# The last group's FFN in two halves of 256 columns, evictions on two engines, two stores

### What does this kernel compute?

```python
x = x + _conv_bn(x, dw0_w, dw0_s, dw0_b, groups=C)
x = x + _ffn(x, f0_w1, f0_s1, f0_b1, f0_w2, f0_s2, f0_b2)
x = x + _windowed_attn(x, wq, wkv, pos, scale_p, dwc_w, dwc_b, proj_w, proj_b)
x = x + _conv_bn(x, dw1_w, dw1_s, dw1_b, groups=C)
x = x + _ffn(x, f1_w1, f1_s1, f1_b1, f1_w2, f1_s2, f1_b2)
```

### What was edited?

The FFN of step 15 is no longer done in tiles of 512 columns but in two halves of 256 (j = 0, 1). The first products go to banks 1 and 2 for j = 0 and 3 and 4 for j = 1, the second products to banks 0 and 5. Of each half ScalarE evicts a = 0 and VectorE a = 1, with a semaphore each. VectorE adds bias and `x1` for each half, and SyncE stores each half by itself, so that there are nine stores.

```diff
+        half_a, half_b = sem("half_a"), sem("half_b")
+        FINAL = 2 * NG - 1
+        HALF_H = ((1, 2), (3, 4))
+        HALF_F = (0, 5)
+
+        def half_of(tile, j):
+            return tile[:, PX * j:PX * j + PX]
...
-            for g in range(3, NG):
+            for g in range(3, NG - 1):
                 store(g)
-            eng.wait_ge(stored, 16 * NG)
+            for j in range(GP):
+                eng.wait_ge(res_ready, FINAL + 1 + j)
+                eng.dma_start(out_v[NG - 1][:, j], half_of(y[:, NG - 1, :], j)).then_inc(stored, 16)
+            eng.wait_ge(stored, 16 * (NG + 1))
...
-            for m in range(LAST + AHEAD + 2, 2 * NG):
+            for m in range(LAST + AHEAD + 2, FINAL):
                 hidden(m)
+            eng.wait_ge(f_ps, FINAL - 1)
+            for j in range(GP):
+                eng.wait_ge(h_ps, 2 * FINAL + 2 * j + 1)
+                eng.activation(half_of(hid[:, FINAL % 2, 0, :], j), bank(HALF_H[j][0])[:, 0:PX], ACT.Relu,
+                               bias=ff("f1b1")).then_inc(half_a, 1)
...
+            def ffn1_half(j):
+
+                if j == 0:
+                    eng.wait_ge(x1_ready, FINAL + 1)
+                    eng.wait_ge(h_ready, 2 * FINAL)
+                else:
+                    eng.wait_ge(x3_ready, NG)
+                for a in range(2):
+                    p = slice(64 * a, 64 * a + 64)
+                    eng.matmul(bank(HALF_H[j][a])[:, 0:PX], w1t[p, 1, :], half_of(x1[p, FINAL % 2, :], j),
+                               start=True, stop=True).then_inc(h_ps, 1)
+
+            def ffn2_half(j):
+
+                if j == 1:
+                    eng.wait_ge(res_ready, 13)
+                for a in range(2):
+                    eng.wait_ge((half_a, half_b)[a], j + 1)
+                    last = eng.matmul(bank(HALF_F[j])[64 * a:64 * a + 64, 0:PX], w2t[:, 1, :],
+                                      half_of(hid[:, FINAL % 2, a, :], j), start=True, stop=True)
+                last.then_inc(f_ps, 1)
...
-            for m in range(12, 2 * NG - 1):
+            for m in range(12, FINAL):
                 conv(m + 1)
                 ffn2(m)
-                ffn1(m + 1)
-            ffn2(2 * NG - 1)
+                if m + 1 < FINAL:
+                    ffn1(m + 1)
+            ffn1_half(0)
+            ffn1_half(1)
+            ffn2_half(0)
+            ffn2_half(1)
...
             residual(14)
-            residual(15)
+            eng.wait_ge(f_ps, FINAL - 1)
+            for j in range(GP):
+                eng.wait_ge(h_ps, 2 * FINAL + 2 * j + 2)
+                eng.tensor_scalar(half_of(hid[:, FINAL % 2, 1, :], j), bank(HALF_H[j][1])[:, 0:PX], ff("f1b1"), 0.0,
+                                  ALU.add, ALU.max).then_inc(half_b, 1)
+            eng.wait_ge(x1_ready, FINAL + 1)
+            for j in range(GP):
+                eng.wait_ge(f_ps, FINAL + 1 + j)
+                eng.scalar_tensor_tensor(half_of(y[:, NG - 1, :], j), bank(HALF_F[j])[:, 0:PX], ff("f1b2"),
+                                         half_of(x1[:, FINAL % 2, :], j), ALU.add, ALU.add).then_inc(res_ready, 1)
```

### What does the profiler show before the change?

How to read it: one execution, slowest core, us unless ns; L and a number is a source line. 1 busy time by engine, 2 the same in 40 slices (tenths; PEclk the granted TensorE clock), 3 DMA queues, 4 the chain that set the end, 5 groups by cost and what they waited for, 6 DMA issues and landing times.

```text
span 194.5 us, 4782 instructions
## 1 busy us (share of the span) xinstructions
PE 179.6 (92%) x1970; PEld 99.3 (51%) x1970; DVE 139.6 (72%) x253; ACT 93.6 (48%) x148; POOL 36.8 (19%) x78
## 2 busy tenths in 40 slices
PE   7989996999999999999999999999999999899783
PEld 6424451447546645973485376457448845533120
DVE  3746896697799999147889699699787193557831
ACT  1464544394294296519715842851874315312410
POOL 1000044009008007200440170071044000000000
PEclk9999999999999999999999999999999999999999
DMA  5999734933000000000260171054026106894922
GB/s 147 242 261 244 167 75 117 234 89 71 0 2 3 0 3 0 3 0 3 77 152 3 61 168 58 0 164 119 3 67 159 57 22 174 224 221 106 243 101 92
DMA packets 15093, 19.13 MB, mean 98 GB/s; under 512 B 2160, under 2 KB 10608, under 8 KB 15072
## 3 DMA queue, kind: packets, MB, share of 16 engines
q1 hardware_dynamic: 13312, 16.80, 35.6%
q10 hardware_dynamic: 1760, 2.04, 3.7%
HBM read 14.50 MB, written 4.33 MB: 97 GB/s over the span
## 4 chain that ended last, share of the span: by engine, by line
PE 74%; DVE 11%; ACT 4%; issue 4%; DMA 4%; SPq 0%; POOL 0%; DVEq 0%; POOLq 0%
PE ps L498 16%; PE ps L633 9%; PE ps L522 9%; PE ps L585 6%; PE ps L539 4%; PE ps L687 4%; PE ps L516 3%; PE ps L693 3%; PE ps L650 3%; PE ps L604 3%; PE ps L589 3%; DMA xr<-x_out 3%; PE ps L543 2%; DVE x L890 2%; PE ps L490 2%
## 5 line engine op out<-in xcount | busy, mean ns | idle before, releaser
L328 POOL TENSOR_SCALAR vmt<-vbot,cst 128x128 f32<-128x128 f32 x48 | 19.6, 428 | 110.8 <-ACT vbot L360 110.8
L498 PE MATMUL ps<-xr,dwst 96*32 96x480 f32 (+1 forms) x288 | 32.1, 579 | 0.3 <-DVE x L778 0.3
L352 ACT ACTIVATE hid<-ps,fst 128x512 f32<-128x512 f32 x32 | 20.3, 687 | 22.1 <-PE ps L516 22.1
L390 ACT ACTIVATE kv<-ps,cst 128x288 f32<-128x288 f32 x32 | 19.9, 789 | 6.2 <-PE ps L589 6.2
L522 PE MATMUL ps<-hid,w2t 128*64 128x512 f32 x64 | 21.1, 616 | 1.5 <-ACT hid L352 1.5
L367 ACT ACTIVATE sq<-tqk 128x1280 f32<-128x1280 f32 x8 | 10.2, 1270 | 24.1 <-DVE tqk L806 23.5
L516 PE MATMUL ps<-x,w1t 64*128 64x512 f32 x64 | 18.1, 640 | 2.6 <-ACT x L344 1.7
L633 PEld LDWEIGHTS ps<-qt,kv 64*64 64x64 f32 x576 | 17.4, 135 | 4.9 <-issue 4.8
L498 PEld LDWEIGHTS ps<-xr,dwst 96*32 96x32 f32 x288 | 8.3, 109 | 21.0 <-issue 21.0
L633 PE MATMUL ps<-qt,kv 64*64 64x14 f32 (+2 forms) x576 | 18.1, 210 | 0.0
L318 POOL TENSOR_SCALAR vmb<-vband,cst 128x512 f32<-128x512 f32 x24 | 16.8, 716 | 0.0
(11 more groups left out here) (113 smaller groups left out, 266.0 us busy)
## 6 DMA issues: line engine op xcount, KB each, us to landing
xr<-x_out SPq DMA_DIRECT2D x16, 264.0 KB, 4.8
xr<-in_x SPq DMA_DIRECT2D x16, 240.0 KB, 5.3
xr<-x_out SPq DMA_DIRECT2D x8, 272.0 KB, 3.5
xr<-in_x SPq DMA_DIRECT2D x8, 256.0 KB, 4.5
out<-y SPq DMA_DIRECT2D x8, 256.0 KB, 2.2
x_out<-x SPq DMA_DIRECT2D x5, 272.0 KB, 2.1
x_out<-x ACTq DMA_DIRECT2D x3, 272.0 KB, 3.1
tband<-in_matrix ACTq DMA_DIRECT2D x1, 784.0 KB, 6.3
```

The lines of the kernel that those rows point to most:

```text
L328: last = eng.tensor_scalar(vmt[:, w, :, :], vbot[:, g, :, :], cc("win_bot")[:, w:w + 1], 0.0, ALU.mult, ALU.add)
L352: eng.activation(hid[:, m % 2, a, :], bank(P_H + a), ACT.Relu, bias=ff(f"f{s}b1")).then_inc(h_ready, 1)
L390: last = eng.activation(kv[:, :, :].rearrange("p (k s) c -> p k (s c)", k=3)[:, :, h:384:NH], src[:, :, h:384:NH], ACT.Copy, scale=cc("hea ...
L498: last = eng.matmul(dst[:, :, max(-dx, 0):HW - max(dx, 0)], dwst[:, s, tile % 2, dx + 1, :], taps_of(m, tile, dx), start=(dx == 0), stop=( ...
```

### How long did it take before?

| what | value |
|---|---|
| time, median of 3 (lowest, highest) | 196.05 us (195.78, 196.54) |
| the profiled execution's own time | 196.44 us |
| its span | 194.5 us |
| TensorE matmuls busy | 179.6 us (92%) |
| VectorE busy | 139.6 us (72%) |
| ScalarE busy | 93.6 us (48%) |
| granted TensorE clock | full in all 40 slices |
| stores of the output | 8, of 256 KB each, 2.2 us from issue to landing (median) |

### What was expected?

The prediction took a serial chain of whole 512-column tiles to bound the program's last four microseconds. Its terms summed as 196.05 - 1.4 (chain) - 0.25 (store) + 0.1 (waits) = 194.5 us, range 193.8 to 195.4.

### Faster or slower?

Change in run time: -1.0%.

| what | before | after |
|---|---|---|
| time, median of 4 (lowest, highest) | 196.12 us (195.78, 196.54) | 194.17 us (193.84, 194.23) |
| ratio to before, 95% interval | | 0.9896 (0.9874 to 0.9918) |
| the profiled execution's own time, span | 196.44 us, 194.5 us | 194.23 us, 192.4 us |

A forecast was written before the change was run, and what follows sets the result against it.

The forecast's parts named there:

- a serial chain bounds the end: Last four microseconds: nothing overlaps, and each step waits for the whole 512-column tile of the one before.
- The chain gets shorter by 1.4 us by halving and dividing: Step 15's FFN to the last sum: with halves, the sums end at 190.0 and 190.5, 1.4 us before 191.91.
- The price of a half: Step 15: an eviction or sum of 256 columns takes 0.42 to 0.45 us, from 0.68 and 0.75.
- The first half's first product: TensorE, step 15: a half's product takes, with some overlap, about 0.65 us instead of 1.1.
- the forecast's own steps: Last FFN: first product starts at 187.57, second half's evictions end about 189.3, second products near 189.55 and 190.0.
- VectorE is free just in time: First half's evictions: VectorE, busy with group 6's residual until 188.44, finishes at about 188.87, ScalarE at 188.65.
- The smaller last store: Program's end: the second store moves 128 KB instead of 256 KB, 0.2 to 0.3 us less.
- The feared crowding of two stores: Last stores on one queue: second pays 0.4 us more issue, lands after 5.1 us; 198.05 us; slower had chance 0.04.
- the first store's issue: Last group's stores: an issue takes 0.4 us, is over before the second half's sum ends, and costs nothing.
- The 0.1 us set aside for extra waits: Last FFN: small waits and two extra issues of matmuls and evictions add about 0.1 us.

### Why was the prediction right?

The main cause of the measured gain is that the last group's FFN (step 15) no longer passes whole tiles from engine to engine. From its first product to the end of its last sum it takes 3.02 us in the trace of the changed kernel and 4.34 us in that of before, 1.32 us less. The last store adds 0.40 us: from the last sum to the end of the span it takes 2.19 us instead of 2.59. Together that is 1.72 us, inside the 1.6 to 2.5 us that the times allow, and it carries most of the 1.95 us between the medians.

- **That a serial chain bounds the end** was right. With its three parts together (halves of 256 columns, evictions divided over ScalarE and VectorE, the last store in two) the traces of before and after differ by 1.72 us in this stretch, and the times by 1.95. The 180 us between the first convolution and the last group's FFN were the same within 0.4 us (180.06 to 180.42) in eight profiles of the two kernels and their variants, so nothing was given back there.
- **The chain gets shorter by 1.4 us by halving and dividing.** It was 1.32 us. The two parts were not priced apart in the prediction; the runs did it. The halves alone, all evictions on ScalarE and one store, took 195.31 us beside 196.09, and the chain took 3.58 us: 0.76 us saved. The dividing alone, with full tiles, saved 0.40 us in the trace and nothing that the times could show (196.18 us, ratio 0.997 to 1.0027). On top of the halves it saved 0.56 us, from 3.58 to 3.02, more than alone. With full tiles it takes one eviction out of the chain and lets VectorE's, of 0.75 us, end it. With halves, ScalarE's four evictions of 1.57 us in a row are what draws out the second product, to 1.74 us instead of 1.15.
- **The price of a half** was taken too low for one and about right for two in a row. An eviction or a sum of 256 columns was put at 0.42 to 0.45 us and took 0.47 to 0.48, but two in a row took 0.84 us on ScalarE and 0.88 on VectorE. The first half's first product was put at 0.65 us and released ScalarE after 0.75. Neither cost the chain anything up to the evictions: the last of them ended 1.73 us after the chain's start (188.92 - 187.19), as in the forecast's own steps (189.3 - 187.57). The missing 0.09 us of the chain's gain comes after that. The last second product ended 2.47 us after the start instead of 2.43, and the last sum ended 0.55 us behind it instead of 0.50: it began at 189.73, when VectorE was still in the first half's sum, and took 0.48 us. For the sums, 0.75 us at 512 columns and 0.48 at 256 split into about 0.21 us that do not shrink and 1.05 ns a column. The Trainium skill, page "VectorE: DVE Perf Modes", section "The TRN2 errata — SBUF-src ops pay a fixed extra latency per instruction", has 120 cycles and, where no faster mode applies, one cycle a column at 0.96 GHz for a source in PSUM, so 0.39 us for 256 columns, an estimate by the page. The slope agrees with this trace (1.05 ns against the page's 1.04), the fixed part is larger here (0.21 us against 0.125).
- **VectorE is free just in time.** The prediction had VectorE held by the residual of group 6 until 0.87 us after the chain's start, and so 0.22 us behind ScalarE with its first eviction. The residual did end after 0.87 us (at 188.06), but ScalarE itself began only at 187.98, so that VectorE began 0.06 us behind it (188.04 by the rows): the dividing lost next to nothing by it.
- **The smaller last store** was put at 0.2 to 0.3 us and brought 0.40: 128 KB land 1.7 to 1.8 us after their issue, 256 KB after 2.1 to 2.2. With one store put back into the changed kernel it took 194.54 us, and the wait for the last store was 1.8 us instead of 1.4; the waits show it, while the times alone are not clear of the noise. Halving only the last sum and its store in the old kernel brought 0.29 us in the trace, since the second sum costs 0.13 us, and nothing visible in the times (196.01 us).
- **The feared crowding of two stores** on one queue, with a time of 198 us, did not come: both landed within 1.8 us. That the first store's issue would be over before the last sum ends, and so cost nothing, held with little to spare: it was issued from 189.84 to 190.19, the last sum ended at about 190.2, and the second issue began at 190.25.
- **The 0.1 us set aside for extra waits** had no counterpart of its own; what there was is in the lengths of the halves.

The sum was 1.55 us and the trace gives 1.72: the store was worth 0.15 us more, the reserve of 0.1 us was not needed, and the chain brought 0.09 us less. The rest of the medians' 1.95 us, 0.23 us, is not the last stretch, and no step of the prediction has it. In the profiles the changed kernel began its first convolution at 6.89 us and the one before at 7.33, and at 7.40 in a second profile. Four of the five other profiles, among them ones whose first 180 us of work are those of the kernel before, began it at 6.51 to 6.66. Spans of the kernel before in 25 other executions went from 193.5 to 195.8 us, so it can be 1.0 us shorter than in the profile first read. Their median is 194.1 us, and that of the changed kernel's four executions 192.35, about 1.75 us less: between the median spans the last stretch's 1.72 us is all there is. That speaks for the start, and the 0.23 us with it, belonging to the execution and not to the change. It is argued, not shown, since the two sets were taken apart from each other and no profile caught the kernel before with an early start.

### What carries over to other kernels?

At the very end of this program no other work hid the chain, and what was taken off the chain came off the span: look there first. Halve the last tile so that the engines overlap, and divide the evictions once the halves have made one engine's row of them the limit. Halving an instruction saves well under half of it (0.75 to 0.48 us, and two halves in a row took 0.88), so price both halves from rows of two widths. When the gain looked for is 1%, read it from stretches that start at one event and end at another, since the spans of one unchanged kernel ranged over 2.3 us here, more than the whole gain.

### What did the hardware show that was not expected?

The start of the program varies. The seven warm-up matmuls, the same in all kernels, took from 4.70 to 6.25 us, with a record of 256 columns at 634 ns at first and, in six of the eight profiles, at 379 ns later, while the granted clock stood at 1.00, the 2.4 GHz level, in every stretch of both profiles compared. TensorE had been idle until 1.2 us. In the kernel before, no warm-up record was shorter than 474 ns (544 in its second profile), and the convolution followed the warm-up directly. In the changed kernel the records got shorter from 3.9 us on, their median was 426 ns, and after the warm-up TensorE stood idle for 0.97 us. What the convolution waited for then was its images: the last part of their load was issued at 2.13 us and landed 4.7 us later, at 6.8, and the convolution began at 6.89. In the kernel before that part landed at 6.6 us (2.13 + 4.5) and in its second profile at 6.4, but the warm-up lasted until 7.4. So in these profiles the first convolution starts at the later of the two, and in the kernel before's that was the end of a long warm-up. Line of the warm-up in the kernel before, and in the changed one:

```profile
L693 PE MATMUL ps<-wqk_bd x14: 474/634/793, 1.2 to 6.9; 128*128 128x256 f32 x14
```
```profile
L730 PE MATMUL ps<-wqk_bd x14: 379/426/797, 1.2 to 5.5; 128*128 128x256 f32 x14
```

The Trainium skill, page "TensorE: Matmul & The Clock Gate", section "What's actually happening", says that the moment at which a cold engine gets faster differs from run to run. The lengths of the records fit that as far as the kernels differ from one another; the two profiles of the kernel before were alike, so that no run here shows it for one kernel. The granted clock of the profile does not show it.
